# The causal mask of an attention stage moved from a vector instruction to a TensorE matmul

## The chip, the cores and the metric

The kernel runs on one core of a Trainium2 chip. The metric is the device time of one execution in microseconds (us); it is written with Bass, engine by engine, with semaphores set by hand. The kernel before takes 2950.68 us, the median of three executions (2946.64 to 2951.09).

## The reference

Two layers, each an attention and a mixture of experts. The stage that matters here is the first one's attention, batch 8, 256 queries, 16 heads of 128, 4 key/value heads, 1601 context keys ahead of the 256 own keys:

```python
k_full = jnp.concatenate([k_ctx, k], axis=1)
v_full = jnp.concatenate([v_ctx, v], axis=1)
causal = jnp.where(j > i, -jnp.inf, 0.0).astype(x.dtype)
mask = jnp.concatenate([jnp.zeros((L, T), x.dtype), causal], axis=1)
scores = jnp.einsum('blhd,bmhd->bhlm', q, k_full) * scale + mask
probs = jax.nn.softmax(scores, axis=-1)
out = jnp.einsum('bhlm,bmhd->blhd', probs, v_full)
```

Only the own keys are masked, and of them only a 128x128 triangle for each tile of 128 queries; the other own tile is either fully visible or left out.

## The kernel before, in words

`attention` works on 256 "heads" n, each a head and a tile of 128 queries against up to 1857 keys; 32 groups (a batch entry and a key/value head) hold 8 of them each. In a group the first four heads are query tile 0 (its keys start at column 128) and the last four query tile 1. A head's scores come in four pieces p of up to 512 keys, and piece p has the PSUM bank `ps_s[:, p]`, one buffer for all heads. Values of four bytes are split in a high and a low part, so every product is three matmuls (`scores`, lines 1258 to 1260; `products`, 1293 to 1295).

The order is written out by hand for each engine in its `body`: two heads make a unit u of 8 slots s. In a slot TensorE does `transposes` of chunk s+2 of the probabilities, `products` of chunk s, and one piece of the scores of a head that is three to four ahead. In slots 3 and 7 the scores' piece 3 comes earlier in the slot. ScalarE does in a slot `high` (copies a transposed chunk to `pt_hi`, tile w_hi in the profile) and one `exp` piece of the head before the one whose scores TensorE makes; VectorE does `low` (tile w_lo), one `piece_maximum`, and after piece 3 `negative_maximum` (line 1113) and `inverse_sum`; GpSimd multiplies the probabilities by the inverse sum. Each `exp` of a head, piece 0 first, needs the head's `neg_max`, so needs the scores of all its four pieces.

The diagonal lies in piece 0. For it `piece_maximum` uses another instruction (line 1102): it adds `mask_bf` (bf16, 128x512: the triangle and zeros) to `ps_s[:, 0]`, writes the sum to the SBUF row buffer `prob[n % 4]` and gives its maximum. `exp` of piece 0 then reads `prob` and not PSUM. With that, the bank of piece 0 is free for the next head's scores once its maximum is taken (`max_ready`); pieces 1 to 3 are free once their `exp` is done (`exp_done`). `exp_done` is counted at the end of ScalarE's row ACTIVATION_READ_ACCUMULATOR, which follows each `exp`. The buffer `prob` is known as `first_prob` for one n in four.

Before the loop, four heads' scores are made in a short prologue. `context_projections`, the stage ahead, casts the constants `ident_bf`, `upper_bf` and `causal_bf`.

Of the kernel before, what the change touches and what calls it, by code (L numbers as in the profile page):

```python
# [7 lines left out]
BF16 = mybir.dt.bfloat16  # L8
U32 = mybir.dt.uint32
U8 = mybir.dt.uint8  # L10
ALU = mybir.AluOpType
ACT = mybir.ActivationFunctionType
AX = mybir.AxisListType

P = 128
# [14 lines left out]
NEG = -1.0e30  # L30
# [497 lines left out]
def context_projections(nc, ctx_dram, kw_dram, wo_dram, q_dram, k_dram, v_dram, r_dram, half, ident, casts, consts_loaded, ones_bf, q_sums, ctx_operands, operands):  # L528
# [15 lines left out]
    with ExitStack() as ctx:  # L544
        sb, psum, sem = scope(ctx, nc)
# [17 lines left out]
        consts_made = sem("consts_made")  # L563
# [20 lines left out]
        with nc.Block() as block:  # L584
# [125 lines left out]
            @block.vector  # L710
            def _(dve):
                def low(i, p):
                    j, _ = pair_place(i, p)
                    dve.wait_ge(c_hi_done, i * 2 + p + 1)
                    if positive((i * 2 + p - 1) * 2):
                        dve.wait_ge(v_done, (i * 2 + p - 1) * 2)
                    nc.vector.tensor_tensor(c_lo[:, j, :, :, :], c_raw[:, j, :, :].rearrange("p t (c n) -> p t c n", c=DC),
                                            c_hi[:, j, :, :, :].bitcast(F32), ALU.subtract).then_inc(c_lo_done, 1)

                def sum_squares(i, t):  # L720
                    dve.wait_ge(square_done, i * TB + t + 1)
                    if positive(i * TB + t - TB + 1):
                        dve.wait_ge(mean_done, i * TB + t - TB + 1)
                    nc.vector.tensor_reduce(sq_sum[:, t % TB, :], squares[:, t % 2, :].rearrange("p (h d) -> p h d", h=NKV),
                                            AX.X, ALU.add).then_inc(sum_done, 1)

                def normalise(i, t):
                    dve.wait_ge(rms_done, i * TB + t + 1)
                    if positive(i * TB + t - TB + 1):
                        dve.wait_ge(t_done, i * TB + t - TB + 1)  # L730
                    nc.vector.tensor_tensor(normed[:, t % TB, :].rearrange("p (h d) -> p h d", h=NKV),
                                            ps_k[:, t % TB, :].rearrange("p (h d) -> p h d", h=NKV),
                                            rms[:, t % TB, :].unsqueeze(2).to_broadcast([P, NKV, HD]), ALU.mult).then_inc(normed_done, 1)

                for t in range(LEAD):
                    sum_squares(0, t)
                normalise(0, 0)

                def low_wo(x):
                    heads = slice(x * WO_HEADS, (x + 1) * WO_HEADS)  # L740
                    dve.wait_ge(wo_hi_done, x + 1)
                    nc.vector.tensor_tensor(wo_lo[:, heads, :], wo_raw[:, heads, :], wo_hi[:, heads, :].bitcast(F32),
                                            ALU.subtract).then_inc(wo_lo_done, 1)

                def low_operand(n):
                    if n < WO_PIECES:
                        low_wo(n)
                    elif n < WO_PIECES + KQ_PIECES:
                        raw, hi, lo = kq_piece(operands, q0, k0, n - WO_PIECES)
                        dve.wait_ge(kq_hi, n - WO_PIECES + 1)  # L750
                        nc.vector.tensor_tensor(lo, raw, hi.bitcast(F32), ALU.subtract).then_inc(kq_lo, 1)
                    else:
                        raw, hi, lo = v_piece(operands, v0, n - WO_PIECES - KQ_PIECES)
                        dve.wait_ge(vv_hi, n - WO_PIECES - KQ_PIECES + 1)
                        nc.vector.tensor_tensor(lo, raw, hi.bitcast(F32), ALU.subtract).then_inc(vv_lo, 1)

                def body(i, last):
                    for t in range(TB):
                        if t % 2 == 0 and not last:
                            low(i, t // 2 + 2)  # L760
                        if exists(t + 1, last):
                            normalise(i, t + 1)
                        if exists(t + LEAD, last):
                            sum_squares(i, t + LEAD)
                        for n in operands_at(i, t):
                            if n:
                                low_operand(n - 1)

                body(0, False)
                dve.wait_ge(consts_loaded[0], consts_loaded[1])  # L770
                nc.vector.memset(ones_bf[:, :], 1.0).then_inc(consts_made, 1)
                for dst, src in casts:
                    nc.vector.tensor_copy(dst[:, 0:P], src[:, :]).then_inc(consts_made, 1)
                nc.vector.memset(casts[-1][0][:, P:PC], 0.0).then_inc(consts_made, 1)
                for i in range(1, LAST - 2):
                    body(i, False)
                body(LAST - 2, False)
                body(LAST - 1, False)
                body(LAST, True)
                low_operand(WO_PIECES + KQ_PIECES + V_PIECES - 1)  # L780
                dve.wait_ge(wo_lo_done, WO_PIECES)
                dve.wait_ge(consts_made, 2 + len(casts))

            @block.gpsimd
            def _(pool):
# [93 lines left out]
PC = 512  # L879
# [63 lines left out]
def attention(nc, q_dram, k_dram, v_dram, r_dram, x_sb, ident, ident_bf, mask_bf, ctx_operands, operands):  # L943
    _, _, _, kq_loaded, v_loaded, wo_hi, wo_lo, first, (kq_hi, kq_lo, vv_hi, vv_lo), _, q_scaled = operands
    with ExitStack() as ctx:
# [42 lines left out]
        with nc.Block() as block:  # L988
# [16 lines left out]
            def _(act):  # L1005
                def exp(i, n, p):
                    _, qt, _ = head(i, n)
                    lo, hi = score_cols(qt, p)
                    hi = min(hi, NKV_USED)
                    if p == 0:  # L1010
                        act.wait_ge(neg_max_ready, i * 16 + n + 1)

                    if p == 0:
                        act.wait_ge(sum_ready, i * 16 + n - 1 + 2)
                    else:
                        act.wait_ge(t_ready, T_CREDIT + i * 64 + 8 * (n // 2 - 2) + 2 * p + 2)
                    source = ps_s[:, p, lo - p * PC:hi - p * PC] if p else prob[n % PB][:, lo:hi]
                    nc.scalar.activation(prob[n % PB][:, lo:hi], source, ACT.Exp,  # L1018
                                         bias=neg_max[:, n % PB:n % PB + 1],
                                         accum_out=piece_sum[:, n % 2, p:p + 1]).then_inc(exp_done, 1)  # L1020

# [72 lines left out]
            def _(dve):  # L1094
                def piece_maximum(i, n, p):
                    _, qt, _ = head(i, n)
                    lo, hi = score_cols(qt, p)
                    hi = min(hi, NKV_USED)
                    if p == 0:
                        dve.wait_ge(t_ready, T_CREDIT + i * 64 + 8 * (n // 2 - 2) + 2)  # L1100
                        dve.wait_ge(scores_ready, i * 64 + 4 * n + 1)
                        nc.vector.tensor_tensor_reduce(prob[n % PB][:, lo:hi], ps_s[:, 0, lo:hi], mask_bf[:, 0:hi - lo], 1.0, 4.0 * NEG,
                                                       ALU.add, ALU.max, piece_max[:, n % 2, 0:1]).then_inc(max_ready, 1)
                        return
                    dve.wait_ge(scores_ready, i * 64 + 4 * n + p + 1)
                    nc.vector.tensor_reduce(piece_max[:, n % 2, p:p + 1], ps_s[:, p, lo - p * PC:hi - p * PC],  # L1106
                                            AX.X, ALU.max).then_inc(max_ready, 1)
# [139 lines left out]
            def _(pe):  # L1247
                def scores(i, n, p):
                    gi, qt, h = head(i, n)
                    lo, hi = score_cols(qt, p)  # L1250
                    if n % 8 == 0 and p == 0:
                        pe.wait_ge(kq_hi, (i * BODY_IT + n // 8 + 1) * KQ_PIECES)
                        pe.wait_ge(kq_lo, (i * BODY_IT + n // 8 + 1) * KQ_PIECES)
                    if not (isinstance(i, int) and 4 * n + p - 3 <= 0):
                        pe.wait_ge(exp_done if p else max_ready, i * 64 + 4 * n + p - 3)
                    out = ps_s[:, p, lo - p * PC:hi - p * PC]
                    qs = slice(qt * P, qt * P + P)
                    nc.tensor.matmul(out, q_hi[gi][:, h, qs], k_hi[gi][:, lo:hi], start=True, stop=False)  # L1258
                    nc.tensor.matmul(out, q_hi[gi][:, h, qs], k_lo[gi][:, lo:hi], start=False, stop=False)  # L1259
                    nc.tensor.matmul(out, q_lo[gi][:, h, qs], k_hi[gi][:, lo:hi], start=False, stop=True).then_inc(scores_ready, 1)  # L1260

                def transposes(i, u, c):
# [1334 lines left out]
def program(nc, x_dram, ctx_dram, ctx_t_dram, mask_dram, wq, wk, wv, wo, wk_ctx, wv_ctx, q_norm_w, k_norm_w,  # L2597
# [7 lines left out]
    with ExitStack() as ctx:  # L2605
# [4 lines left out]
        iota = sb("iota", [P, P])  # L2610
        upper_bf = sb("upper_bf", [P, P], BF16)
        ones_bf = sb("ones_bf", [P, P], BF16)
        causal_bf = sb("causal_bf", [P, PC], BF16)
        half = sb("half", [P, 64])
        mean_var = sb("mean_var", [P, NT, 2])
        rstd = sb("rstd", [P, NT])
# [72 lines left out]
```

## Time and profile before

| | |
|---|---|
| median of three executions | 2950.68 us |
| the profiled execution, its own time | 2950.68 us |
| its span, first to last instruction | 2948.9 us |
| granted TensorE clock, mean | 0.973 |
| busy: PE / DVE / ACT / POOL | 96% / 70% / 67% / 57% |
| attention stage, about | 565 to 2384 us of the span |

PE is TensorE's matmuls and PEld its weight loads, which overlap them; DVE is VectorE, ACT ScalarE, POOL GpSimd. L1258 is line 1258 of the kernel. A row of the timeline has its start and its duration in us, and in brackets how long the engine stood idle before it and what ended that. Matmul durations overlap, so costs of matmuls are read from start to start.

### The profile page before, as it was taken

How to read it: one execution, taken by the hardware profiler on the slowest of the kernel's cores; microseconds unless marked ns; L12 is line 12 of the kernel's file. 1: busy time of each engine (PE TensorE's matmuls, PEld its weight loads, DVE VectorE, ACT ScalarE, POOL GpSimd, SP SyncE). 2: the span in 40 equal slices, each digit the busy share in tenths (PEclk: the TensorE clock that was granted, in tenths of full speed). 3: DMA queues.
4: the chain of work that ended last, by engine and by line, in shares of the span. 5: the costliest groups of instructions: out<-in, count | busy, mean ns of one | idle time of the engine just before them, and what ended most of it. 6: DMA issues, size and time to landing. Idle time of an engine off the chain costs nothing. (4 is left out here: it accounts for less than half of the span.)

```text
span 2948.9 us, 58572 instructions
## 1 busy us (share of the span) xinstructions
PE 2819.9 (96%) x18451; PEld 2456.9 (83%) x18477; DVE 2060.3 (70%) x4768; ACT 1988.2 (67%) x4950; POOL 1687.5 (57%) x2119
## 2 busy tenths in 40 slices
PE   7989999799999999999999999999999998699698
PEld 6768888699999999999999999999999975488655
DVE  7975444577777777777777777777777758665544
ACT  5656666677777777777777777777777739666211
POOL 6766663466655656665665665565666446465122
PEclk9999999899999999999999999999999989799699
DMA  5447667512111111111111211211111010453510
GB/s 179 136 141 214 207 207 207 192 42 70 56 42 70 56 42 70 56 42 60 52 56 42 70 56 42 70 56 42 70 56 42 1 49 1 132 154 106 187 38 26
DMA packets 249671, 253.40 MB, mean 86 GB/s; under 512 B 12470, under 2 KB 225599, under 8 KB 249376
## 3 DMA queue, kind: packets, MB, share of 16 engines
q1 hardware_dynamic: 229856, 228.92, 23.9%
q10 hardware_dynamic: 17312, 15.73, 1.9%
q0 software_dynamic: 2208, 5.12, 0.6%
q8 instruction: 148, 2.42, 0.3%
q14 instruction: 147, 1.20, 0.1%
HBM read 165.71 MB, written 84.93 MB: 85 GB/s over the span
## 5 line engine op out<-in xcount | busy, mean ns | idle before, releaser
L1030 ACT ACTIVATE w_hi<-ps_t 128x512 fp32r<-128x512 f32 (+2 forms) x1024 | 568.6, 555 | 353.6 <-PE ps_t L1273 345.1
L1132 DVE TENSOR_TENSOR w_lo<-ps_t,w_hi 128x512 fp32r<-128x512 f32 (+2 forms) x1024 | 655.8, 640 | 179.1 <-ACT w_hi L1030 175.2
L1106 DVE TENSOR_REDUCE piece_max<-ps_s 128x1 f32<-128x512 f32 (+1 forms) x768 | 472.2, 622 | 239.1 <-PE ps_s L1260 222.7
L1293 PE MATMUL ps_o<-w_hi,v_hi 128*128 128x256 f32 (+1 forms) x1856 | 595.5, 321 | 0.0
L1203 POOL TENSOR_SCALAR prob<-prob,inv_sum 128x512 f32<-128x512 f32 (+2 forms) x768 | 477.9, 642 | 190.1 <-DVE inv_sum L1122 190.1
L1295 PE MATMUL ps_o<-w_hi,v_lo 128*128 128x256 f32 (+1 forms) x1856 | 523.3, 282 | 0.0
L1294 PE MATMUL ps_o<-w_lo,v_hi 128*128 128x256 f32 (+1 forms) x1856 | 522.1, 281 | 0.0
L1273 PE MATMUL ps_t<-ident,prob 128*128 128x128 f32 (+1 forms) x2784 | 517.7, 273 | 0.0
L1273 PEld LDWEIGHTS ps_t<-ident,prob 128*128 128x128 f32 (+1 forms) x2784 | 357.4, 140 | 62.3 <-DVE w_lo L1132 8.7
L1258 PE MATMUL ps_s<-k_hi,q_hi 128*128 128x512 f32 (+2 forms) x1024 | 396.5, 387 | 10.4 <-PEq L57 4.8
L1259 PE MATMUL ps_s<-k_lo,q_hi 128*128 128x512 f32 (+2 forms) x1024 | 377.7, 369 | 0.0
L1260 PE MATMUL ps_s<-k_hi,q_lo 128*128 128x512 f32 (+2 forms) x1024 | 375.7, 367 | 0.0
L1018 ACT ACTIVATE prob<-ps_s,neg_max 128x512 f32<-128x512 f32 (+1 forms) x576 | 366.8, 637 | 0.0
L1294 PEld LDWEIGHTS ps_o<-w_lo,v_hi 128*128 128x128 f32 (+1 forms) x1856 | 353.5, 190 | 0.0
L1293 PEld LDWEIGHTS ps_o<-w_hi,v_hi 128*128 128x128 f32 (+1 forms) x1856 | 351.8, 190 | 0.0
L1295 PEld LDWEIGHTS ps_o<-w_hi,v_lo 128*128 128x128 f32 (+1 forms) x1856 | 349.7, 188 | 0.0
L1218 POOL TENSOR_TENSOR v_lo<-raw_v,v_hi 128x512 fp32r<-128x512 f32 x124 | 149.3, 1214 | 192.6 <-ACT v_hi L1046 192.6
L1273 PE MATMUL ps_t<-ident,first_prob 128*128 128x128 f32 (+1 forms) x928 | 230.2, 272 | 1.4 <-DVE w_lo L1132 1.2
L1211 POOL TENSOR_TENSOR k_lo<-raw_k,k_hi 128x480 fp32r<-128x480 f32 x124 | 148.8, 1221 | 139.2 <-ACT k_hi L1039 139.2
L1258 PEld LDWEIGHTS ps_s<-k_hi,q_hi 128*128 128x128 f32 x1024 | 194.9, 190 | 35.9 <-ACT prob L1018 18.3
L1260 PEld LDWEIGHTS ps_s<-k_hi,q_lo 128*128 128x128 f32 x1024 | 194.1, 190 | 28.3
L1259 PEld LDWEIGHTS ps_s<-k_lo,q_hi 128*128 128x128 f32 x1024 | 196.0, 191 | 3.0
(297 smaller groups left out, 6435.6 us busy)
## 6 DMA issues: line engine op xcount, KB each, us to landing
v_scratch<-v_out SPq DMA_DIRECT2D x120, 256.0 KB, 3.0
raw_k<-k_scratch SPq DMA_DIRECT2D x32, 960.0 KB
raw_v<-v_scratch SPq DMA_DIRECT2D x32, 960.0 KB
k_scratch<-k_out SPq DMA_DIRECT2D x104, 256.0 KB, 2.7
q_scratch<-out_t SPq DMA_DIRECT2D x64, 256.0 KB, 2.5
r_all<-r_scratch SPq DMA_DIRECT2D x32, 512.0 KB
raw_q<-q_scratch SPq DMA_DIRECT2D x32, 512.0 KB
first_prob<-in_ctx_t ACTq DMA_DIRECT2D x50, 256.0 KB, 2.8
```

The source lines that it names most:

```text
L1018: nc.scalar.activation(prob[n % PB][:, lo:hi], source, ACT.Exp, bias=neg_max[:, n % PB:n % PB + 1], accum_out=piece_sum[:, n % 2, p:p + 1] ...
L1030: nc.scalar.activation(pt_hi[keys, k % RING, cols], ps_t[keys, k % 2, cols], ACT.Copy).then_inc(hi_done, 1)
L1106: nc.vector.tensor_reduce(piece_max[:, n % 2, p:p + 1], ps_s[:, p, lo - p * PC:hi - p * PC], AX.X, ALU.max).then_inc(max_ready, 1)
L1132: nc.vector.tensor_tensor(pt_lo[keys, k % RING, cols], ps_t[keys, k % 2, cols], pt_hi[keys, k % RING, cols].bitcast(F32), ALU.subtract).th ...
L1203: nc.gpsimd.tensor_scalar(prob[n % PB][:, lo:hi], prob[n % PB][:, lo:hi], inv_sum[:, n % PB:n % PB + 1], 1.0, ALU.mult, ALU.mult).then_inc ...
L1258: nc.tensor.matmul(out, q_hi[gi][:, h, qs], k_hi[gi][:, lo:hi], start=True, stop=False)
L1259: nc.tensor.matmul(out, q_hi[gi][:, h, qs], k_lo[gi][:, lo:hi], start=False, stop=False)
L1260: nc.tensor.matmul(out, q_lo[gi][:, h, qs], k_hi[gi][:, lo:hi], start=False, stop=True).then_inc(scores_ready, 1)
L1273: last = nc.tensor.transpose(ps_t[0:keys, k % 2, at:at + P], prob[(2 * u + j) % PB][:, blk * P:blk * P + keys], ident[:, :])
L1293: nc.tensor.matmul(out, v_hi[gi][keys, vs], pt_hi[keys, k % RING, cols], start=blk == (0 if qt else 1), stop=False)
L1294: nc.tensor.matmul(out, v_hi[gi][keys, vs], pt_lo[keys, k % RING, cols], start=False, stop=False)
L1295: last = nc.tensor.matmul(out, v_lo[gi][keys, vs], pt_hi[keys, k % RING, cols], start=False, stop=blk == KB - 1)
```

## The change

The mask is added by TensorE instead: a fourth matmul, `ident_bf` times `mask_bf` (128x128 bf16), accumulates the triangle onto 128 columns of piece 0's bank between the second and the third score matmul. Piece 0 is then handled as the other pieces are, on VectorE, on ScalarE, and in the wait that frees its bank. `causal_bf` shrinks from 512 to 128 columns.

```diff
 # context_projections, vector
-                    nc.vector.tensor_copy(dst[:, 0:P], src[:, :]).then_inc(consts_made, 1)
-                nc.vector.memset(casts[-1][0][:, P:PC], 0.0).then_inc(consts_made, 1)
+                    nc.vector.tensor_copy(dst[:, :], src[:, :]).then_inc(consts_made, 1)
...
-                dve.wait_ge(consts_made, 2 + len(casts))
+                dve.wait_ge(consts_made, 1 + len(casts))
 # attention, scalar: exp
+                    act.wait_ge(t_ready, T_CREDIT + i * 64 + 8 * (n // 2 - 2) + 2 * p + 2)
                     if p == 0:
                         act.wait_ge(sum_ready, i * 16 + n - 1 + 2)
-                    else:
-                        act.wait_ge(t_ready, T_CREDIT + i * 64 + 8 * (n // 2 - 2) + 2 * p + 2)
-                    source = ps_s[:, p, lo - p * PC:hi - p * PC] if p else prob[n % PB][:, lo:hi]
-                    nc.scalar.activation(prob[n % PB][:, lo:hi], source, ACT.Exp,
+                    nc.scalar.activation(prob[n % PB][:, lo:hi], ps_s[:, p, lo - p * PC:hi - p * PC], ACT.Exp,
 # attention, vector: piece_maximum
-                    if p == 0:
-                        dve.wait_ge(t_ready, T_CREDIT + i * 64 + 8 * (n // 2 - 2) + 2)
-                        dve.wait_ge(scores_ready, i * 64 + 4 * n + 1)
-                        nc.vector.tensor_tensor_reduce(prob[n % PB][:, lo:hi], ps_s[:, 0, lo:hi], mask_bf[:, 0:hi - lo], 1.0, 4.0 * NEG,
-                                                       ALU.add, ALU.max, piece_max[:, n % 2, 0:1]).then_inc(max_ready, 1)
-                        return
 # attention, tensor: scores
-                        pe.wait_ge(exp_done if p else max_ready, i * 64 + 4 * n + p - 3)
+                        pe.wait_ge(exp_done, i * 64 + 4 * n + p - 3)
...
                     nc.tensor.matmul(out, q_hi[gi][:, h, qs], k_lo[gi][:, lo:hi], start=False, stop=False)
+                    if p == 0:
+                        nc.tensor.matmul(ps_s[:, 0, lo:lo + P], ident_bf[:, :], mask_bf[:, :], start=False, stop=False,
+                                         skip_group_check=True)
                     nc.tensor.matmul(out, q_lo[gi][:, h, qs], k_hi[gi][:, lo:hi], start=False, stop=True).then_inc(scores_ready, 1)
 # program
-        causal_bf = sb("causal_bf", [P, PC], BF16)
+        causal_bf = sb("causal_bf", [P, P], BF16)
```

## Rows read from the trace of the kernel before

**Rows 1.** Busy time by stretch; the columns are named in the first line.

```profile
core 0: us, PE busy (x) PEld busy (x) DVE busy (x) ACT busy (x) POOL busy (x), PEclk, DMA share, GB/s
565.00:2384.00 1819.00, 1808.42 (x13120) 1674.37 (x13120) 1375.99 (x3266) 1373.47 (x3510) 1091.26 (x1396) 1.00 0.15 53
```

**Rows 2.** Waits of TensorE, 621 to 2312 us: total us, times, longest.

```profile
PEld ps_s L1258 <- ACT prob L1018: 13.7, 60, 0.2
PEld ps_t L1273 <- DVE w_lo L1132: 8.4, 31, 0.3
PEld ps_s L1258 <- ACT first_prob L1018: 6.6, 30, 0.2
```

**Rows 3.** Groups by line and form, 600 to 2000 us.

```profile
L1018 ACT ACTIVATE prob<-ps_s,neg_max 128x512 f32<-128x512 f32 x300 | 207.7, 692 | 0.0
L1018 ACT ACTIVATE prob<-prob,neg_max 128x512 f32<-128x512 f32 x75 | 54.1, 721 | 18.0 <-DVE neg_max L1113 18.0
L1102 DVE CUSTOM_DVE_ANT_0 prob<-ps_s,causal_bf 128x512 f32<-128x512 f32 x74 | 50.9, 688 | 0.0
L1102 DVE DVE_READ_ACCUMULATOR2_ANT piece_max<- 128x1 f32 x199 | 16.6, 83 | 0.0
L1106 DVE TENSOR_REDUCE piece_max<-ps_s 128x1 f32<-128x512 f32 x398 | 274.5, 690 | 93.4 <-PE ps_s L1260 80.6
```

**Rows 4.** Timeline from one head's last scores to the next head's piece 1.

```profile
1161.40 0.31 PE L1260 MATMUL ps_s<-k_hi,q_lo 128*128 128x322 f32 x1
...
1162.95 0.72 ACT L1018 ACTIVATE prob<-prob,neg_max 128x512 f32<-128x512 f32 x1 [0.17 <-DVE neg_max L1113]
...
1163.03 0.19 PEld L1258 LDWEIGHTS ps_s<-k_hi,q_hi 128*128 128x128 f32 x1
...
1163.58 0.19 ACT L1018 ACTIVATION_READ_ACCUMULATOR prob<-prob,neg_max 128x1 f32 x1
...
1163.84 0.42 PEld L1273 LDWEIGHTS ps_t<-ident,prob 128*128 128x128 f32 x4 [0.27 <-DVE w_lo L1132]
...
1164.98 0.21 ACT L1018 ACTIVATION_READ_ACCUMULATOR prob<-ps_s,neg_max 128x1 f32 x1
...
1165.24 0.19 PEld L1258 LDWEIGHTS ps_s<-k_hi,q_hi 128*128 128x128 f32 x1 [0.24 <-ACT prob L1018]
```

**Rows 5.** Timeline at four other heads: piece 0's exp end, the next piece 0's first load.

```profile
1120.70 0.19 ACT L1018 ACTIVATION_READ_ACCUMULATOR prob<-prob,neg_max 128x1 f32 x1
1120.79 0.19 PEld L1258 LDWEIGHTS ps_s<-k_hi,q_hi 128*128 128x128 f32 x1
...
1135.66 0.19 PEld L1258 LDWEIGHTS ps_s<-k_hi,q_hi 128*128 128x128 f32 x1
1135.68 0.19 ACT L1018 ACTIVATION_READ_ACCUMULATOR prob<-prob,neg_max 128x1 f32 x1
...
1148.45 0.19 PEld L1258 LDWEIGHTS ps_s<-k_hi,q_hi 128*128 128x128 f32 x1
1148.62 0.19 ACT L1018 ACTIVATION_READ_ACCUMULATOR prob<-prob,neg_max 128x1 f32 x1
...
1170.32 0.19 ACT L1018 ACTIVATION_READ_ACCUMULATOR prob<-prob,neg_max 128x1 f32 x1
1170.52 0.19 PEld L1258 LDWEIGHTS ps_s<-k_hi,q_hi 128*128 128x128 f32 x1
```

**Rows 6.** Timeline of TensorE in the later memory attention, 128 columns wide.

```profile
2639.85 0.28 PE L2144 MATMUL ps_s<-t_lo,xt_hi 128*128 128x128 f32 x1
2639.96 0.23 PE L2146 MATMUL ps_s<-pen,row 128*128 128x128 bf16 x1
2640.00 0.31 PE L2147 MATMUL ps_s<-t_hi,xt_lo 128*128 128x128 f32 x1
2640.14 0.28 PE L2143 MATMUL ps_s<-t_hi,xt_hi 128*128 128x128 f32 x1
2640.26 0.27 PE L2144 MATMUL ps_s<-t_lo,xt_hi 128*128 128x128 f32 x1
...
2640.48 0.62 PE L2156 MATMUL ps_t<-ident,prob 128*128 128x128 f32 x4
```

## The prediction

> **What bounds the kernel now.** I read the busy time by stretch first. In the attention stage TensorE is busy for 1808 of 1819 us at full granted clock, while VectorE and ScalarE have 1376 and 1373 us of work, 76% [rows 1]. Then the waits: in 1691 us of that stage TensorE stands still for 13.7 + 6.6 us behind ScalarE and 8.4 us behind VectorE, never for longer than 0.3 us [rows 2]. So TensorE sets the time; what it gets to do is paid in full, and what the others save is worth at most those 28.7 us. The third view is the timeline, which shows how close the others follow: the order repeats every 8 heads (32 such blocks in 1819 us, some 56.8 us each), and the question for this change is when a head's `exp` of piece 0 ends against the moment when TensorE begins the next head's piece 0.
>
> **The added matmul.** 252 heads of the loop and 4 of the prologue each get one bf16 matmul of 128 columns, with a weight load of its own, among four-byte matmuls. The trace has that very pattern in the later memory attention, in a tail of 128 columns [rows 6]: from L2144 to the next L2143 with the bf16 row between them it is 2640.14 - 2639.85 = 0.29 us, and from L2144 to the next work without one 2640.48 - 2640.26 = 0.22 us. The 16 such tails that the trace records have 0.30 as their median, so the added row costs 0.30 - 0.22 = 0.08 us. Bounds: not under 0.04 us, the step from L2146's start to L2147's, and not over 0.12 us, a four-byte matmul of 128 columns (2640.14 to 2640.26), which pays a slower weight load. I take 0.08, as it is the same pattern; the neighbours here are wider (384 or 512 columns), which is why I keep both ends. 8 x 0.08 = 0.64 us for each block of 8 heads.
>
> On the same step the Trainium skill, page "VectorE: DVE Perf Modes", section "The TRN2 errata — SBUF-src ops pay a fixed extra latency per instruction", has a matmul at max(60, 6 + FD) cycles of 2.4 GHz, an estimate of 134 cycles or 0.056 us for 128 columns; by that figure the block's term would be 0.45 us and the total 6 us less, but the row has the weight load in it and decides.
>
> **The new wait.** TensorE's `scores(n, 0)` waited for the maximum of head n-1's piece 0, which had long been taken. Now it waits for `exp(n-1, 0)`. That one comes last in a chain which starts only at the end of `scores(n-1, 3)`: maximum of piece 3, `neg_max`, `exp`, its accumulator read. Behind the waiting scores stand all of TensorE's next transposes and products, in order, and through them everybody.
>
> How late it would be is in the trace, because the same `exp` runs today. In one head [rows 4] the last scores begin at 1161.40, `exp` of piece 0 begins at 1162.95 with `neg_max` as its releaser and its accumulator read ends at 1163.58 + 0.19 = 1163.77; TensorE loads the first weights of the next piece 0 at 1163.03. The semaphore takes 0.05 us, as piece 1 shows, where TensorE does wait for an `exp`: read end 1164.98 + 0.21 = 1165.19, load at 1165.24. So piece 0 would be held by 1163.77 + 0.05 - 1163.03 = 0.79 us. The same sum at the other heads of a block [rows 5]: 1120.89 + 0.05 - 1120.79 = 0.15; 1135.87 + 0.05 - 1135.66 = 0.26; 1148.81 + 0.05 - 1148.45 = 0.41; and 1170.51 + 0.05 - 1170.52 = 0.04. Of the eight heads of a block one is as the last of these once more (0.04), and two have the `exp` done 0.06 to 0.08 us in time. Eight heads: 0.79 + 0.15 + 0.26 + 0.41 + 2 x 0.04 = 1.69 us.
>
> **What that is reduced by.** First, `exp` of piece 0 reads PSUM instead of SBUF: 692 against 721 ns at 512 columns [rows 3], 0.03 us less in each of the four late heads, and enough to leave 0.01 of each 0.04. I count 1.69 - 4 x 0.03 - 2 x 0.04 = 1.49 us. Bound: nothing saved. The same section of "VectorE: DVE Perf Modes" in the Trainium skill gives ScalarE 224 fixed cycles from SBUF and 172 from PSUM, an estimate of 0.043 us; by it the total would be some 2 us less.
>
> Second, a wait that comes behind another is taken up by it. In the head of [rows 4] TensorE today waits 0.27 us at 1163.84 for w_lo and 0.24 us at 1165.24 for the `exp` of piece 1. Neither hangs on the scores of piece 0 that are held: w_lo comes from transposes made before them, and the `exp` of piece 1 from ScalarE's own queue. If TensorE comes 0.75 us later, both are over. That is 0.51 us less. The other waits for ScalarE of a block, two of 0.22 us, stand at piece 3 and follow transposes of the same head, so they move with TensorE and stay. Net 1.49 - 0.51 = 0.98 us for each block. Bound: nothing taken up, 1.49.
>
> **What costs nothing.** VectorE's piece 0 takes 690 ns as before (688) and loses its 83 ns accumulator read [rows 3]: 256 x 0.083 = 21 us of an engine with 443 us to spare; it is worth something only where w_lo is late, which is under bounds below. `exp` of piece 0 now waits for `t_ready`, for transposes of a head four back that VectorE waited for before in an earlier slot, so it is there. The cast and the memset in the stage ahead are one or two short instructions, once. The bank of piece 0 stays full for longer, but its only next user is the wait already counted. The prologue's four heads: their piece 0 now starts after `exp` of piece 0 and ends about as `exp` of piece 1 does, on which piece 1 waits already; under 0.5 us in all.
>
> **The sum.** 252 heads are 31.5 blocks: 31.5 x (0.64 + 0.98) = 51 us. The profiled execution took 2950.68 us (span 2948.9), which is also the median: 2950.7 + 51 = 3002 us, 1.7% slower. Its own range: with the matmul at 0.04 us, 31.5 x (0.32 + 0.98) = 41, 2992 us; at 0.12 us and no saving on ScalarE (0.20 more a block), 31.5 x (0.96 + 1.18) = 67, 3018 us.
>
> **The rivals.**
> - *Nothing is taken up.* The waits at w_lo and piece 1 come back after the new one, since ScalarE and VectorE take up the delayed work later too. 31.5 x (0.64 + 1.49) = 67 us, 3018 us; at 0.12 us and no saving 31.5 x (0.96 + 1.69) = 83, 3034 us. Against it: those waits hang on work issued before. Chance 0.14.
> - *The wait hides, only the matmul is paid.* While TensorE does the mask and the first waits, ScalarE and VectorE clear their queues, and the `exp` of piece 0 comes in time. 31.5 x 0.64 = 20 us, 2971 us. For it: five of eight are late by 0.26 us or less or not at all. Against: in [rows 4] ScalarE stands idle before the `exp`; it is a chain, not a queue, and it starts from TensorE's own scores. Chance 0.13.
> - *Faster: the relief wins.* TensorE's present waits go, because `w_lo` and the `exp` pieces come earlier by the 83 and 29 ns, and piece 0 is not held. It decides if the `exp` read ends 0.05 us ahead of the load in all heads, against 0.79 us late now in one. -28.7 x (1819/1691) = -31, plus 252 x 0.04 = 10: 2930 us. Chance 0.03.
> - *No change.* Relief and matmul cancel: -20 and +20, 2951 us. That the change does not do what it says belongs here, if TensorE took the mask in idle time; it has 11 us of it. Chance 0.03.
> - *The clock falls.* It is granted in full through the stage [rows 1], with waits to 0.3 us; with waits of 0.8 us in each block it might drop to its lower level of 1.2 GHz for a part. If one tenth of TensorE's 1808 us ran at half rate, +181 us, above 3180 us. Nothing in the rows speaks for it. The Trainium skill, "TensorE: Matmul & The Clock Gate", section "A second HAM failure mode: psum-queue depth-cycling", tells of such short frequent idles turning the clock down. Chance 0.03.
> - The forecast, waits and matmul both: chance 0.64.
>
> **How the numbers follow.** Forecast and first rival cover 2992 to 3034 with 0.78; I trim the top, which needs every bound at once, and reach down to the second rival: 2970 to 3030, with about 0.88 in it. A measurement here can tell 0.2%, some 6 us. Faster 0.03, within 0.2% 0.03, slower 0.94.
>
> **What the changed profile would show.** Right: a wait of `ps_s` L1258 (its line in the new kernel) for the `exp` of some 45 to 55 us more than now over the stage, with one of about 0.75 us in each block; w_lo's 8.4 us gone; the `exp` of piece 0 at 692 ns; 256 bf16 rows with 0.08 us from start to start; blocks of 58.0 us; both other engines' idle time grown. Wrong: blocks of 57.0 us without waits at piece 0 (second rival), waits at w_lo unchanged (first), granted clock under 1.00 (last). I would be wrong above all if a delay of TensorE shortens the chain from piece 3 to `exp`, of which each step was taken from an undelayed run.

## The result and the profile after

The changed kernel takes 3015.81 us (median of four, 3013.23 to 3017.15) against 2950.23 us for the kernel before (also a median of four, one execution more than the table above had): a ratio of 1.0225, interval 1.0213 to 1.0238, 65.6 us slower. The prediction said 3002, 51 us slower, by waits and the added matmul together. Both causes are there; two terms were mis-sized.

The busy time by stretch of the changed kernel, which answers to [rows 1] (columns as there):

```profile
565.00:2445.00 1880.00, 1854.89 (x13369) 1669.88 (x13368) 1403.79 (x3006) 1378.79 (x3510) 1089.99 (x1396) 1.00 0.15 51
```

The stage has grown by 61 us, and TensorE's clock is granted in full as before. VectorE and ScalarE have not got less to do: 1404 and 1379 us against 1376 and 1373. For VectorE the reason is in the starts of its rows, a masked piece before the change and a plain one after it, both of 512 columns:

```profile
1165.16 0.68 DVE L1102 CUSTOM_DVE_ANT_0 prob<-ps_s,causal_bf 128x512 f32<-128x512 f32 x1
1165.76 0.08 DVE L1102 DVE_READ_ACCUMULATOR2_ANT piece_max<- 128x1 f32 x1
1165.76 0.69 DVE L1132 TENSOR_TENSOR w_lo<-ps_t,w_hi 128x512 fp32r<-128x512 f32 x1
```

```profile
1067.64 0.69 DVE L1097 TENSOR_REDUCE piece_max<-ps_s 128x1 f32<-128x512 f32 x1
1068.24 0.41 DVE L1131 TENSOR_TENSOR c_lo<-ps_o,c_hi 128x256 fp32r<-128x256 f32 x1
```

The accumulator read of the masking instruction starts together with VectorE's next instruction, so its 83 ns cost nothing. From start to start the masking instruction and its read take 0.61 us at 512 columns, the plain maximum 0.60 to 0.61 where the next instruction has nothing to wait for (medians, 800 to 1400 us). So the change takes nothing off VectorE there.

TensorE's waits between 621 and 2312 us (us in total, times, longest), against [rows 2]:

```profile
PEld ps_s L1252 <- issue: 49.9, 231, 0.3
PEld ps_s L1249 <- ACT prob L1015: 39.8, 116, 0.7
...
PE ps_s L1249 <- ACT prob L1015: 13.8, 29, 0.5
PEld ps_s L1249 <- ACT first_prob L1015: 6.4, 29, 0.2
```

(The row with PE is part of the same wait, as the matmul sees it.) Three things are to be seen. The wait of the scores' first load (L1249) for an `exp` was 13.7 us and is 39.8, with 0.7 us the longest. The wait at w_lo is gone. And there is a row that no step foresaw: the mask's own weight load, L1252, stands up to 0.3 us behind "issue", for nothing that the profile shows. It is not a cost in itself: it is the time in which the matmul ahead streams and in which its load, unlike the others, does not start.

The groups by line and form, 600 to 2000 us, against [rows 3]:

```profile
L1015 ACT ACTIVATE prob<-ps_s,neg_max 128x512 f32<-128x512 f32 x357 | 246.0, 689 | 17.5 <-DVE neg_max L1104 13.6 <-PE ps_t L1267 3.9
...
L1097 DVE TENSOR_REDUCE piece_max<-ps_s 128x1 f32<-128x512 f32 x479 | 330.8, 691 | 104.0 <-PE ps_s L1254 82.9
...
L1252 PE MATMUL ps_s<-causal_bf,ident_bf 128*128 128x128 bf16 x191 | 43.9, 230 | 0.0
```

The `exp` from PSUM is 689 ns against 721 from SBUF, the maximum 691 ns. What counts for the wait is the time from the start of the `exp` to the end of its accumulator read: 0.77 us from PSUM and 0.82 from SBUF (medians at 512 columns, 800 to 1400 us), 0.05 us less rather than 0.03.

The head that answers to [rows 4], on the timeline of the changed kernel:

```profile
1062.28 0.31 PE L1254 MATMUL ps_s<-k_hi,q_lo 128*128 128x322 f32 x1
...
1063.64 0.16 DVE L1104 TENSOR_REDUCE neg_max<-piece_max 128x1 f32<-128x4 f32 x1
...
1063.84 0.69 ACT L1015 ACTIVATE prob<-ps_s,neg_max 128x512 f32<-128x512 f32 x1 [0.17 <-PE ps_t L1267]
...
1064.42 0.19 ACT L1015 ACTIVATION_READ_ACCUMULATOR prob<-ps_s,neg_max 128x1 f32 x1
...
1064.66 0.19 PEld L1249 LDWEIGHTS ps_s<-k_hi,q_hi 128*128 128x128 f32 x1 [0.69 <-ACT prob L1015]
1064.67 0.50 PE L1249 MATMUL ps_s<-k_hi,q_hi 128*128 128x512 f32 x1 [0.48 <-ACT prob L1015]
...
1065.24 0.10 PEld L1252 LDWEIGHTS ps_s<-causal_bf,ident_bf 128*128 128x128 bf16 x1 [0.28 <-issue]
...
1065.39 0.57 PEld L1267 LDWEIGHTS ps_t<-ident,prob 128*128 128x128 f32 x4
...
1066.63 0.19 PEld L1249 LDWEIGHTS ps_s<-k_hi,q_hi 128*128 128x128 f32 x1
```

From the last scores' start to the `exp` it is 1.56 us, as before (1.55). The accumulator read ends at 1064.61 and the load follows at 1064.66, 0.05 us later. The two waits that stood behind it in [rows 4], at the transposes and at piece 1, show no bracket any more.

At the other heads, against [rows 5]:

```profile
1035.44 0.19 ACT L1015 ACTIVATION_READ_ACCUMULATOR prob<-ps_s,neg_max 128x1 f32 x1
1035.68 0.19 PEld L1249 LDWEIGHTS ps_s<-k_hi,q_hi 128*128 128x128 f32 x1 [0.16 <-ACT prob L1015]
...
1048.84 0.20 ACT L1015 ACTIVATION_READ_ACCUMULATOR prob<-ps_s,neg_max 128x1 f32 x1
1049.10 0.19 PEld L1249 LDWEIGHTS ps_s<-k_hi,q_hi 128*128 128x128 f32 x1 [0.30 <-ACT prob L1015]
```

**Where the time went, step by step.** Two stretches of exactly one block of 8 heads, before and after (columns as in [rows 1]):

```profile
1050.29:1106.66 56.37, 56.34 (x413) 52.22 (x412) 42.92 (x103) 43.06 (x111) 34.55 (x44) 1.00 0.15 55
```

```profile
1006.14:1064.66 58.52, 57.95 (x418) 52.21 (x418) 43.87 (x95) 43.24 (x111) 34.52 (x45) 1.00 0.15 53
```

A block takes 56.37 us before and 58.52 after. The blocks repeat to a few hundredths, all but the last few of the stage, where scores run out. Lay the loads of both blocks side by side in their order and call the lag how much later a load comes in the changed block, counted from the block's start. The lag grows by 0.17, 0.23, 0.36 and 0.75 us at four of the eight piece 0 waits, 1.51 in all; by 0.12 to 0.13 us at each of the eight mask matmuls, 1.04; and shrinks by 0.06 us at the transposes behind the longest wait and by 0.29 at the piece 1 behind them. 1.51 + 1.04 - 0.35 = 2.20, against 2.15 measured. 31.5 x 2.15 = 68 us; the medians differ by 65.6. The profiled executions' spans differ by 62.4. Of the 5 us between that and the blocks' 68, 3 lie ahead of the stage, whose first scores start at 562.06 instead of 565.12 us. That lies within what executions of the same code differ: in the profiles of the four experiments below that have the changed kernel's code ahead of this stage the first scores start anywhere from 562.15 to 565.86 us.

The brackets understate a wait on PEld: rows of loads are 0.19 us long but follow each other at 0.12, so the load row ahead still lasts 0.07 us into the wait. 0.69, 0.30 and 0.16 in brackets are 0.75, 0.36 and 0.23 of lag.

### The profile page after: what moved, and what is told of

Same layout as the page of the kernel before. It is cut to its first block and busy times, and to the rows that moved or that the text cites. A ratio compares the mean times of both kernels' runs of the same rounds, so it can differ in the third digit from the quotient of the medians.

```text
span 3011.3 us, 58598 instructions
## 1 busy us (share of the span) xinstructions
PE 2865.1 (95%) x18733; PEld 2451.1 (81%) x18733; DVE 2089.1 (69%) x4511; ACT 1993.3 (66%) x4950; POOL 1686.2 (56%) x2119
## 5 line engine op out<-in xcount | busy, mean ns | idle before, releaser
L1097 DVE TENSOR_REDUCE piece_max<-ps_s 128x1 f32<-128x512 f32 (+2 forms) x1024 | 631.8, 623 | 257.4 <-PE ps_s L1254 229.7
L1015 ACT ACTIVATE prob<-ps_s,neg_max 128x512 f32<-128x512 f32 (+2 forms) x768 | 487.3, 635 | 44.0 <-DVE neg_max L1104 35.2
L1249 PE MATMUL ps_s<-k_hi,q_hi 128*128 128x512 f32 (+2 forms) x1024 | 403.7, 394 | 27.6 <-ACT prob L1015 18.3
L1254 PE MATMUL ps_s<-k_hi,q_lo 128*128 128x512 f32 (+2 forms) x1024 | 396.8, 388 | 0.0
L1250 PE MATMUL ps_s<-k_lo,q_hi 128*128 128x512 f32 (+2 forms) x1024 | 376.8, 368 | 0.0
L1249 PEld LDWEIGHTS ps_s<-k_hi,q_hi 128*128 128x128 f32 x1024 | 194.2, 190 | 68.1 <-ACT prob L1015 47.0
L1254 PEld LDWEIGHTS ps_s<-k_hi,q_lo 128*128 128x128 f32 x1024 | 196.9, 192 | 22.5
L1250 PEld LDWEIGHTS ps_s<-k_lo,q_hi 128*128 128x128 f32 x1024 | 195.1, 191 | 2.9
```

Source lines behind the costliest of these rows:

```text
L1015: nc.scalar.activation(prob[n % PB][:, lo:hi], ps_s[:, p, lo - p * PC:hi - p * PC], ACT.Exp, bias=neg_max[:, n % PB:n % PB + 1], accum_out ...
```

## The experiments

All ratios are to the kernel before, whose median was 2948.72 us with the first four kernels and 2948.58 with the last four.

**The mask matmul alone.** The kernel before with these lines added:

```diff
                     nc.tensor.matmul(out, q_hi[gi][:, h, qs], k_lo[gi][:, lo:hi], start=False, stop=False)
+                    if p == 0:
+                        nc.tensor.matmul(ps_s[:, 0, lo:lo + P], ident_bf[:, :], mask_bf[:, 0:P], start=False, stop=False,
+                                         skip_group_check=True)
```

> The kernel before plus the mask matmul alone (piece 0 still goes through VectorE's masking instruction, which adds the same triangle once more, and its bank is freed by the maximum as before). Theory A, from the trace after: a mask matmul costs 0.13 us from start to start, less 0.13 us in the one head of eight where a wait for piece 1's exp stands behind it: 0.91 us a block, 31.5 blocks, +29 us (2979). The prediction's term: 0.08 us each, less 0.08 once: 0.56 us a block, +18 us (2968).

2974.5 us, ratio 1.0093 (1.0078 to 1.0108): +25.8 us, a block of 57.22 us, so +0.85. That is above the prediction's 0.56 and just under 0.91: eight times 0.13 less 0.19 taken up by the waits at the transposes and at piece 1.

**The wait alone.** From the changed kernel:

```diff
-                    if p == 0:
-                        nc.tensor.matmul(ps_s[:, 0, lo:lo + P], ident_bf[:, :], mask_bf[:, :], start=False, stop=False,
-                                         skip_group_check=True)
```

> The changed kernel without its mask matmul (the causal mask is left out, so this part of the computation is missing). Theory A: waits at piece 0 of 1.51 us a block, of which 0.35 are taken from waits that stood behind them: 1.16 x 31.5 = +37 us (2987). The prediction's terms: 1.49 - 0.51 = 0.98, +31 us (2981). If nothing is taken up: 1.49, +47 us (2997). If mask and wait hide each other in part, this and the mask alone add to more than the whole change's +65.

2985.26 us, 1.0129 (1.0114 to 1.0145): +36.5 us, a block of 57.48, +1.11. Its waits are those of the changed kernel, without the mask's row:

```profile
PEld ps_s L1249 <- ACT prob L1015: 40.0, 118, 0.7
PE ps_s L1249 <- ACT prob L1015: 13.8, 29, 0.5
PEld ps_s L1249 <- ACT first_prob L1015: 6.7, 30, 0.2
```

"Nothing is taken up" asked for 47 us and is out. The two halves add to 62.3 us and 1.96 us a block, against 65.6 and 2.15 of the whole: each half alone takes up some of the same waits behind it (0.19 and about 0.4), and together they can take them up only once (0.35).

**The wait on the old path.** From the kernel before:

```diff
-                        pe.wait_ge(exp_done if p else max_ready, i * 64 + 4 * n + p - 3)
+                        pe.wait_ge(exp_done, i * 64 + 4 * n + p - 3)
```

> The kernel before with one edit: TensorE's piece 0 waits for the exp instead of the maximum. VectorE's masking and ScalarE's exp from SBUF stay. Theory A: the wait alone makes the cost, with exp of piece 0 0.03 to 0.04 us later in each of the four late heads and 0.04 us in two more: 0.2 us a block above the run without the mask matmul, so 1.36 x 31.5 = +43 us (2993). Rival: the relief of VectorE (83 ns a head) matters for the waits, then it is 10 us or more above that run.

2991.43 us, 1.0146 (1.0131 to 1.0162): +42.7 us, a block of 57.65, 0.17 above the run without the mask matmul. So that one wait, with nothing else changed, is most of the loss, and all that the new path of piece 0 through ScalarE and VectorE is worth beside it is 6 us. By the lags of the two runs it is the shorter `exp`: each of the four late heads waits 0.03 to 0.04 us longer here, and two heads that do not wait there wait 0.04.

**Piece 0 later.** From the changed kernel, TensorE's `body`:

```diff
+                            if sp == 1 and more:
+                                scores(i, n, 0)
                             if s == 3 and more:
                                 scores(i, n, sp)
                             products(i, u, s)
-                            if sp < 3 and more:
+                            if 0 < sp < 3 and more:
                                 scores(i, n, sp)
```

> The changed kernel with TensorE's piece 0 of the scores moved behind the next slot's transposes, 0.43 us later in its order; all else the same. Theory A (it is the wait for the exp, at a fixed distance from the scores of piece 3): waits of 0.75, 0.36, 0.23, 0.17 us a block shrink to 0.32 and nothing, 1.19 x 31.5 = 37 us back, +28 us over before (2979). Rival (TensorE is held by something that moves along with its order, as the queues of VectorE and ScalarE): little comes back, above +55 us (3006).

3022.77 us, 1.0251 (1.0237 to 1.0265), slower than the change itself: my expectation missed by 44 us, and the time lies in the rival's range. Its waits, 700 to 1900 us:

```profile
PEld ps_t L1267 <- DVE w_lo L1123: 32.6, 65, 0.7
...
PE ps_t L1267 <- DVE w_lo L1123: 17.0, 43, 0.5
PEld ps_s L1249 <- ACT prob L1015: 4.4, 20, 0.2
PEld ps_s L1249 <- ACT first_prob L1015: 4.4, 20, 0.2
```

The long waits for the `exp` are gone, as they should be where they hang on the distance from piece 3; what is left is the 0.2 us at piece 3. But the transposes of the next slot now follow the products at once, and wait up to 0.7 us for w_lo. By their place in the order the 0.7 us of piece 0's matmuls were what covered VectorE's `low` there; no run tests that by itself. So TensorE is held by the `exp` as theory A has it, and by VectorE's queue, as the rival has it, once piece 0 has moved. At this place piece 0 is not free either; other places were not tried.

**The width of the mask matmul.** The changed kernel with 256, and with 32 columns (for 256 the constant too is made 256 wide, its upper half zero; those lines are left out here):

```diff
-                        nc.tensor.matmul(ps_s[:, 0, lo:lo + P], ident_bf[:, :], mask_bf[:, :], start=False, stop=False,
+                        nc.tensor.matmul(ps_s[:, 0, lo:lo + 2 * P], ident_bf[:, :], mask_bf[:, 0:2 * P], start=False, stop=False,
```

```diff
-                        nc.tensor.matmul(ps_s[:, 0, lo:lo + P], ident_bf[:, :], mask_bf[:, :], start=False, stop=False,
+                        nc.tensor.matmul(ps_s[:, 0, lo:lo + 32], ident_bf[:, :], mask_bf[:, 0:32], start=False, stop=False,
```

> The changed kernel with the mask matmul 256 columns wide (the upper half of the operand is zero). If a mask matmul of 128 costs 0.13 us because the four-byte weight load of the next matmul can't hide behind so short a one, the further 128 columns give that load cover and cost little: +0 to +6 us over the changed kernel (3015 to 3021). If 0.13 us are columns plus a fixed step, they cost their own time, 0.053 to 0.06 us each: +13 to +15 us (3029).

> The changed kernel with the mask matmul only 32 columns wide (96 of the 128 columns of the triangle are left out of the computation). Load theory: the next weights still have to come in behind it, so nearly all of the 0.13 us stays: 0 to -4 us against the changed kernel (3012 to 3016). Column theory: 96 columns less, 0.04 us each: -10 us (3006).

3015.22 us (1.0228, 1.0214 to 1.0242) and 3015.59 us (1.0229, 1.0216 to 1.0243); blocks of 58.51 and 58.49 us, as with 128 columns (58.52). The rows of both kernels show that the width did change:

```profile
L1253 PE MATMUL ps_s<-causal_bf,ident_bf 128*128 128x256 bf16 x191 | 54.1, 283 | 0.0
```

```profile
L1252 PE MATMUL ps_s<-causal_bf,ident_bf 128*128 128x32 bf16 x192 | 36.4, 190 | 0.0
```

From 32 to 256 columns the price does not move. Up to 256 columns it is not the matmul's columns that are paid. That it is the weights that come in behind it is read from the loads, in the next section.

For 512 columns the trace of the kernel before has an answer, in rows that the prediction did not use. The memory attention of [rows 6] has wide pieces too, and in them the two-byte matmul of L2146 is 512 columns wide:

```profile
2642.55 0.40 PE L2144 MATMUL ps_s<-t_lo,xt_hi 128*128 128x512 f32 x1
2642.78 0.10 PEld L2146 LDWEIGHTS ps_s<-pen,row 128*128 128x128 bf16 x1 [0.27 <-issue]
2643.25 0.40 PE L2143 MATMUL ps_s<-t_hi,xt_hi 128*128 128x512 f32 x1
2643.48 0.39 PE L2144 MATMUL ps_s<-t_lo,xt_hi 128*128 128x512 f32 x1
2643.95 0.27 PE L2156 MATMUL ps_t<-ident,prob 128*128 128x128 f32 x1
```

(The matmul of L2146 itself is not among the records here.) With it, L2144 to L2143 is 0.70 us; without it, L2144 to the next work is 0.47. It costs 0.23 us, what a matmul of 512 columns takes there in any case (L2143 to L2144), and its load stands behind "issue" just as the mask's does. So the price is the longer of two times: 0.13 us, or the matmul's own columns where these take longer.

**The mask twice.**

```diff
                         nc.tensor.matmul(ps_s[:, 0, lo:lo + P], ident_bf[:, :], mask_bf[:, :], start=False, stop=False,
                                          skip_group_check=True)
+                        nc.tensor.matmul(ps_s[:, 0, lo:lo + P], ident_bf[:, :], mask_bf[:, :], start=False, stop=False,
+                                         skip_group_check=True)
```

> The changed kernel with the mask matmul issued twice in a row. Load theory: the second has a two-byte load, which is quick, and adds 0.06 to 0.08 us: +15 to +20 us (3031 to 3036). If each mask matmul costs 0.13 us whatever stands beside it: +33 us (3049).

3030.39 us, 1.0278 (1.0264 to 1.0292): 15 us above one mask by the medians, 0.38 us a block by the trace (58.90), so 0.05 to 0.06 us for each second one, at or just under the low end of what the load theory said. One more two-byte pair costs less than half of the first.

**Piece 3 later.** From the kernel before:

```diff
-                            if s == 7 and more:
-                                scores(i, n, sp)
                             if ahead:
                                 transposes(i, u + (s + 2) // 8, (s + 2) % 8)
-                            if s == 3 and more:
+                            if sp == 3 and more:
                                 scores(i, n, sp)
```

> The kernel before with the scores' piece 3 in slot 7 placed behind that slot's transposes, as slot 3 has it. It asks for the waits that the kernel before still has: two of 0.22 us a block at piece 3 (14 us in all) go, since the exp that they wait for has 0.2 to 0.4 us more. If nothing follows, 2936. Rival: the chain from piece 3 to the exp starts later by as much, the wait at piece 1 (0.24 us) and the wait at w_lo grow, and it ends between 2945 and 2965.

2957.68 us, 1.0031 (1.002 to 1.0042), a block of 56.61: in the rival's range. TensorE's waits, 621 to 2312 us:

```profile
PEld ps_t L1273 <- DVE w_lo L1132: 15.8, 63, 0.3
PEld ps_s L1258 <- ACT prob L1018: 7.2, 30, 0.2
```

The waits for the `exp` fall from 20.3 to 7.2 us against [rows 2], those at w_lo rise from 8.4 to 15.8. By the brackets that is a gain, and the kernel lost 9 us. The loss is in waits too short to get a bracket:

```profile
1209.59 0.19 PEld L1295 LDWEIGHTS ps_o<-w_hi,v_lo 128*128 128x128 f32 x1
1209.65 0.21 ACT L1018 ACTIVATION_READ_ACCUMULATOR prob<-ps_s,neg_max 128x1 f32 x1
1209.91 0.19 PEld L1258 LDWEIGHTS ps_s<-k_hi,q_hi 128*128 128x128 f32 x1
```

The load of the next scores comes 0.32 us after the load ahead of it, where the loads of the products follow each other at 0.12, and 0.05 us after the end of the accumulator read of piece 1's `exp` (1209.86), as at the waits for an `exp` above. Against the kernel before, the lag grows by 0.20 us at this load and by 0.13 to 0.15 at a second one of the same kind in each block, some 10 us in 31.5 blocks. So the rival's chain is what happened: it starts later by piece 3's delay, and TensorE waits for it at piece 1. No kernel run here beats the one before.

## Why the prediction was right, and where its steps were not

- **TensorE sets the time: right.** The stage's growth is TensorE's waits and its added work.
- **The new wait, 1.49 us a block: right.** 1.51 measured, and head by head 0.75, 0.36, 0.23, 0.17 against 0.76, 0.38, 0.23, 0.12 (the read values less 0.03). That the sums meet to 0.02 us is in part luck: the last head waits 0.05 us longer than was read, and the `exp` from PSUM saves 0.05 us a head to the end of its read where 0.03 was counted. The prediction also took 0.04 off each of two heads where its own words give 0.03. The chain could be read off the undelayed trace because it begins at TensorE's own scores: whatever delays TensorE moves the chain with it. The wait on the old path shows the mechanism alone.
- **The added matmul, 0.08 us: mis-sized.** It is 0.13 us, over the upper bound of 0.12 too: 0.40 us a block and 13 us in all more than the sum had. The tail of [rows 6] is the same pattern of operations but not the same state. There all matmuls are 128 columns, and the pace is set by weight loads already, 0.11 to 0.12 us each; the added pair costs only what its quick load adds. In the attention the matmuls are 384 or 512 columns wide and hide their loads whole, and the mask breaks that. In the kernel before, the load of the third score matmul (L1260) starts as the second matmul (L1259) begins to stream:

```profile
1163.38 0.40 PE L1259 MATMUL ps_s<-k_lo,q_hi 128*128 128x512 f32 x1
1163.38 0.19 PEld L1260 LDWEIGHTS ps_s<-k_hi,q_lo 128*128 128x128 f32 x1
1163.61 0.40 PE L1260 MATMUL ps_s<-k_hi,q_lo 128*128 128x512 f32 x1
```

  In the changed one

```profile
1057.91 0.19 PEld L1250 LDWEIGHTS ps_s<-k_lo,q_hi 128*128 128x128 f32 x1
1058.15 0.40 PE L1250 MATMUL ps_s<-k_lo,q_hi 128*128 128x512 f32 x1
1058.38 0.10 PEld L1252 LDWEIGHTS ps_s<-causal_bf,ident_bf 128*128 128x128 bf16 x1 [0.27 <-issue]
1058.39 0.20 PEld L1254 LDWEIGHTS ps_s<-k_hi,q_lo 128*128 128x128 f32 x1
1058.51 0.14 PEld L1267 LDWEIGHTS ps_t<-ident,first_prob 128*65 128x65 f32 x1
```

  the mask's load starts only at 1058.38, when L1250's matmul (started at 1058.15, 0.23 us of streaming) is through, and the four-byte load of L1254 right with it; the load after that comes 0.12 us later. That 0.12 to 0.13 us, one four-byte load that no wide matmul covers, is the price, and 32, 128 or 256 columns fit under it. The second mask matmul, with its two-byte load, adds only 0.05; a fixed charge of 0.13 us for each mask matmul fits neither that nor the 0.23 us of 512 columns. What no run separates is why the two-byte load starts late: a mask matmul with four-byte operands was not run. On this the Trainium skill, "TensorE: Matmul & The Clock Gate", section "LDWEIGHTS (loading the stationary operand)", has a load at P/1.2 ns, an estimate of 0.107 us for 128 columns; the trace's 0.12 is near it, and a sum with the load in the matmul's place would have given 27 us instead of 20. The same page, section "Architectural detail: the array is 16× 32×32, not 1× 128×128", says that TensorE's queue can pull a weight load ahead of matmuls in flight; the trace agrees for four-byte loads among four-byte matmuls (L1260's at 1163.38) and shows that the two-byte load here was not pulled.
- **What is taken up behind the wait, 0.51 us: mis-sized.** Both waits went, as said, but they were worth 0.35. The bracket of 0.27 us at w_lo was idle time of the loads alone: L1260's matmul had 0.24 us to stream from 1163.61 on, until 1163.85, and the late load came at 1163.84, and by the lag of the products behind the transposes TensorE had lost only 0.06. The wait at piece 1 was worth 0.29, more than its bracket of 0.24. That is 0.16 us a block, 5 us in all.
- **What costs nothing: right in the sum, wrong in one reason.** VectorE loses its 83 ns accumulator read, but that read ran under the next instruction: VectorE gains no 21 us, its busy time in the stage grows by 28, and since the waits at w_lo are gone after the change this costs TensorE nothing. The new `exp` row names PE's ps_t as its releaser where [rows 4] named `neg_max`, for the same 0.17 us; `neg_max` ends at 1063.80 and the `exp` begins at 1063.84, so it is still `neg_max` that it waits for, and `t_ready` costs nothing that can be seen.
- **The rivals.** "Nothing is taken up" came nearest in its number (3018) and is wrong in its cause: the wait-only run lies 10 us below what it asks. "The wait hides" is out by 45 us, "the relief wins" by the sign; the relief is 6 us, all of it ScalarE's as far as the lags show, and no run has it without the new wait. In favour of "the wait hides" the prediction counted five of eight heads as late by 0.26 us or less or not at all; by its own rows it is six, but the waits are there all the same. The clock did not fall: 1.00 through the stage, with waits of 0.75 us in every block.
- **What the profile would show.** The blocks were to be 58.0 us and are 58.5; w_lo's waits are gone, as said. The bracketed waits for the `exp` were to grow by 45 to 55 us and grew by 26 (from 20.3 to 46.2 by the load's rows). The forecast left out that the wait at piece 1 goes, and that a bracket holds 0.06 to 0.07 us less than the wait and very short waits get none.

The terms put right: 31.5 x (1.04 + 1.51 - 0.35) = 69 us where 51 was said. It overshoots the measured 65.6 by 4, of which 31.5 x 0.05 = 2 us is between the sum of the steps and the block itself; the rest is small beside what one execution differs from the next, and in the last block, which has no scores ahead of it and grows less.

## What to carry to other kernels

When a change hands a buffer back at a later event, do not ask how long that event takes but from where its chain starts: if it starts at the waiting engine's own work, the chain keeps its length and the lateness can be read off the trace of before, one head at a time. A small matmul put between wide ones is priced by the weight load that it can no longer cover, and by its own columns only where these take longer; take its price from a row whose neighbours are wide too. This trace had such rows, at 512 columns, and their idle loads would have given the warning. And a bracket on a load is a cost only by what the matmul in flight does not cover.

## What the runs showed of the hardware that was not expected

- The price of a 32, 128 or 256 column bf16 matmul between four-byte matmuls of 384 or 512 columns is the same 0.13 us (blocks of 58.49, 58.52, 58.51 us), and a second one right behind it adds 0.05 (a block of 58.90 us). At 512 columns, in the memory attention, it is 0.23.
- The two-byte weight load behind a four-byte matmul started only when that matmul had streamed, 0.16 us of idle loads where that has 384 columns and 0.27 where it has 512 (256 times in the stage, 55.4 us), while four-byte loads start as the matmul ahead begins. The memory attention of the kernel before shows the same, 48 times and 13.9 us.
- VectorE's accumulator read of 83 ns starts together with the next instruction and adds nothing: the masking instruction with it takes 0.61 us from start to start at 512 columns, the plain maximum 0.60 to 0.61.
- An accumulated `exp` at 512 columns takes 0.77 us from PSUM and 0.82 from SBUF to the end of its accumulator read, and TensorE's load follows 0.05 us later.
